# Score masks and maxima moved into the 64x64 matmuls, and a turned normalization, in a decoder block

### What is the reference?

```python
x = transpose(mask, (0, 2, 1))              # mask: normalized x, 32 x 64 x 256; t = 256 tokens
q, k, v = split(x @ w_in.T + b_in, 3)       # 8 heads of 8 channels
scores = einsum('bqhd,bkhd->bhqk', q, k) / sqrt(8)
scores = where(abs(i - j) <= 64, scores, finfo.min)
attn = softmax(scores)
o = einsum('bhqk,bkhd->bqhd', attn, v).reshape(n, t, e)
o = transpose(o @ w_out.T + b_out, (0, 2, 1))
out = einsum('nit,io->not', relu(o) * encodings, w_ct) + b_ct
```

### What does the change do?

The scores' mask is now added in both directions by two 64x64 matmuls with the identity per bank. The maxima, negated and split in three bf16 parts on VectorE, are turned by one matmul and become three more rows of the query stack (51 instead of 48), against rows of ones in the key stack; the `pick` matmuls, `shift` and its copies go. The same part of the split is written to its several places by one transfer with a broadcast source, 6 transfers a tile instead of 12, and the third part later in the step. The weighted output is turned by four transposes, inverted and multiplied on VectorE at [128 x 32] and [128 x 256], and turned back by two. The keys' scores start at unit 6 instead of 5.

```diff
-MAXIMA = 64
-THIRD = 96
-WAY = (0, 1, 2, 0)
-
-ORDER = ((0, 0, 0, 1, 1, 2), (0, 1, 2, 0, 1, 0))
+PARTS = 3
+ONES = ROWS + PARTS
+
+WHERE = ((slice(0, 3), slice(3, 6, 2), slice(4, 5)), (slice(2, 5), slice(1, 6, 4), slice(0, 1)))
...
     LAGS = 6
-    LATE = 5
+    LATE = 6
...
-                for j, done, n in ((0, part0_done, 2 * (i + 1)), (1, part1_done, i + 1), (2, part2_done, i + 1)):
+                def parts(j, done, n):
                     want_alone(sp, done, n, passed)
-                    for qk, order in enumerate(ORDER):
-                        for term in range(TERMS):
-                            if order[term] == j:
-                                sp.dma_start(scratch[s, qk, :, term, :, :], split[:, s, qk, j, :]).then_inc(written[s], 16)
-                want_alone(sp, written[s], 2 * TERMS * 16 * (own + 1), passed)
+                    for qk in range(2):
+                        at = WHERE[qk][j]
+                        m = len(range(6)[at])
+                        sp.dma_start(scratch[s, qk, :, :, at, :].rearrange("x d m t -> (x d) m t"),
+                                     split[:, s, qk, j, :].rearrange("p (o t) -> p o t", o=1).broadcast_to([P, m, D])).then_inc(written[s], 16)
+
+                parts(0, part0_done, 2 * (i + 1))
+                parts(1, part1_done, i + 1)
+            if live(t, 3):
+
+                want_alone(sp, less_copied, t - 3 + 1, passed)
+                s = (s0 - 3) % SLOTS
+                for g in range(2):
+                    sp.dma_start(stack[0][64 * g + ROWS:64 * g + ONES, s, :, :, :].rearrange("j n h (k q) -> j (n h k) q", q=64),
+                                 less_rows[:, s, 64 * g:64 * g + 64]).then_inc(less_in[s], 16)
+            if live(t, 1):
+                i, s = t - 1, (s0 - 1) % SLOTS
+                parts(2, part2_done, i + 1)
+                want_alone(sp, written[s], 6 * 16 * (own + 1), passed)
 
                 want_alone(sp, t_done, BOTH * (i - 2), passed)
                 for qk in range(2):
                     for g in range(2):
                         sp.dma_start(stack[qk][64 * g:64 * g + ROWS, s, :, :, :].rearrange("r n h t -> r (n h) t"),
-                                     scratch[s, qk].rearrange("(x g) m d t -> g (m d) x t", g=2)[g]).then_inc(stacked[s], 16)
+                                     scratch[s, qk].rearrange("(x g) d m t -> g (d m) x t", g=2)[g]).then_inc(stacked[s], 16)
...
-            if live(t, 4):
-
-                i = t - 4
-                for n in range(2):
-                    pool.wait_ge(rden_done, 4 * i + 2 * n + 2)
-                    want(pool, y_done, 2 * i + n - 1)
-                    pool.tensor_tensor(on[:, n, :], oT[:, n, :], rden[:, n, :], ALU.mult).then_inc(on_done, 1)
...
-        def scores(n, b, s, ps, left, right):
-
+        def scores(n, b, s, ps, left, right, rows):
+
+            for g in range(2):
+                half = slice(64 * g, 64 * g + 64)
+                pe.matmul(masked_out(ps[half], b), c["identb_16"][half, half], mask_of(b, half), start=True, stop=False, skip_group_check=True)
             for hp, kb, col, tok, w in units(b):
                 for g in range(2):
-                    r = slice(64 * g, 64 * g + ROWS)
+                    r = slice(64 * g, 64 * g + rows)
                     m = pe.matmul(ps[64 * g:64 * g + 64, col:col + w], left[r, s, n, hp, 64 * kb:64 * kb + 64],
                                   right[r, s, n, hp, tok:tok + w], start=False, stop=False, skip_group_check=True)
...
-            if u == 0 and live(t, 3):
-
-                i, s = t - 3, (s0 - 3) % SLOTS
-                pe.wait_ge(top_bd_done, i + 1)
-
-                want(pe, rden_done, 4 * (i - 1))
-                for qb in range(KB):
-                    for j in (2, 3):
-                        m = pe.matmul(ps_c[32 * j:32 * j + 32, 64 * qb:64 * qb + 64], top_bd[:, s, qb, :], c["ident2"][:],
-                                      start=True, stop=True)
-                m.then_inc(shift_ps, 1)
+            if u == 1 and live(t, 3):
+
+                i = t - 3
+                pe.wait_ge(less2, i + 1)
+
+                pe.wait_ge(v_copied, min(t - 1, TILES))
+                want(pe, x2_done, t - 5)
+                pe.matmul(ps_b[0:PARTS * 32, 0:P], less[:].rearrange("p j r -> p (j r)"), c["identb_16"][:], start=True, stop=True).then_inc(less_turned, 1)
...
-            if u == 7 and live(t, 4):
-
-                i = t - 4
-                pe.wait_ge(oT_copied, 2 * i + 2)
-                if live(t, 3):
-
-                    pe.wait_ge(shift_r, i + 2)
-                pe.matmul(ps_c[:], c["den_rows"][:], oT[:].rearrange("p n t -> p (n t)"), start=True, stop=True).then_inc(den_done, 1)
+            if u in (8, 9) and live(t, 4):
+
+                i, n = t - 4, u - 8
+                pe.wait_ge(oT_copied, 2 * i + n + 1)
+                if n == 0:
+                    want(pe, onT_copied, i)
+                for half in range(2):
+                    m = pe.transpose(ps_c[:, (2 * half + n) * P:(2 * half + n + 1) * P], oT[:, n, half * P:(half + 1) * P], c["ident"][:])
+                m.then_inc(o_turned, 1)
+            if u == 0 and live(t, 5):
+
+                pe.wait_ge(on_done, t - 5 + 1)
+                for half in range(2):
+                    m = pe.transpose(ps_c[:, half * P:(half + 1) * P], on[:, half * P:(half + 1) * P], c["ident"][:])
+                m.then_inc(on_turned, 1)
...
-                for n in range(2):
-                    pe.wait_ge(on_done, 2 * i + n + 1)
-                    pe.matmul(ps_b[64 * n:64 * n + 64, 0:D], c["w_out"][:], on[:, n, :], start=True, stop=True).then_inc(y_done, 1)
+                if live(t, 3):
+                    pe.wait_ge(less_copied, t - 3 + 1)
+                pe.wait_ge(onT_copied, i + 1)
+                pe.matmul(ps_b[:, 0:D], c["w_out"][:], onT[:], start=True, stop=True).then_inc(y_done, 1)
...
-            if u == 11 and live(t, 3):
-                weighted(t - 3, (s0 - 3) % SLOTS, 0)
+            if u == 0 and live(t, 4):
+                weighted(t - 4, (s0 - 4) % SLOTS, 0)
...
-                    ps, b = ps_s[u % 2], u % BANKS
-                    pe.matmul(masked_out(ps, b), c["identb_16"][:], mask_of(b), start=True, stop=False, skip_group_check=True)
-                    scores(u // BANKS, b, s, ps, stack[0], stack[1]).then_inc(s_done, 1)
+                    scores(u // BANKS, u % BANKS, s, ps_s[u % 2], stack[0], stack[1], ROWS).then_inc(s_done, 1)
                 lag, n, b = by_key(t, u)
                 if live(t, lag):
 
                     i, s = t - lag, (s0 - lag) % SLOTS
                     e = BOTH * i + BANKS * n + b
-                    if isinstance(t, int) and t == 3 and n == 0 and b == 0:
-                        pe.wait_ge(band_set, SLOTS)
                     if n == 0 and b == 0:
-                        pe.wait_ge(shift1, 2 * (i + 1))
-                        pe.wait_ge(shift2, i + 1)
+                        pe.wait_ge(less_in[s], 32 * (tile_turn(turn, s0, lag) + 1))
                     want(pe, exp_done, e - 1)
-                    ps = ps_t[b % 2]
-                    for j, (hp, kb, col, tok, w) in enumerate(units(b)):
-                        pe.matmul(ps[:, col:col + w], c["pick_16"][:, n * HP + hp, :], shift[:, s, WAY[kb], tok:tok + w],
-                                  start=(j == 0), stop=False, skip_group_check=True)
-                    scores(n, b, s, ps, stack[1], stack[0]).then_inc(t_done, 1)
+                    scores(n, b, s, ps_t[b % 2], stack[1], stack[0], ONES).then_inc(t_done, 1)
...
-                if u == 2 and live(t, 3):
-                    i, s = t - 3, (s0 - 3) % SLOTS
-
-                    act.wait_ge(shift_r, i + 1)
-                    want(act, shift2, i)
-                    nc.scalar.copy(shift_tail[THIRD:], shift_rest[THIRD:]).then_inc(shift1, 1)
-
-                    want(act, t_done, BOTH * (i - 2))
-                    nc.scalar.copy(shift[MAXIMA:THIRD, s], threefold(shift_rest[MAXIMA:THIRD])).then_inc(shift1, 1)
+                if u == 1 and live(t, 4):
+                    copy_o(t - 4, 0)
+                if u == 1 and live(t, 5):
+
+                    act.wait_ge(on_turned, t - 5 + 1)
+                    want(act, y_done, t - 5)
+                    nc.scalar.copy(onT[:], ps_c[:, 0:D]).then_inc(onT_copied, 1)
...
-            if u == 1 and live(t, 3):
-
-                i, s = t - 3, (s0 - 3) % SLOTS
-                dve.wait_ge(shift0, i + 1)
-                want(dve, shift1, 2 * i)
-                nc.vector.scalar_tensor_tensor(out=shift_rest[MAXIMA:], in0=shift_head[MAXIMA:], scalar=c["less_first"][MAXIMA:],
-                                               in1=ps_c[MAXIMA:, 0:D], op0=ALU.mult, op1=ALU.add).then_inc(shift_r, 1)
...
-            if u == 3 and live(t, 3):
-
-                i, s = t - 3, (s0 - 3) % SLOTS
-                dve.wait_ge(shift1, 2 * i + 1)
-                want(dve, t_done, BOTH * (i - 2))
```

(139 more changed lines are left out.)

### Where does the old version spend its time?

How to read it: one execution, slowest core, us unless ns; L and a number is a source line. 1 busy time by engine, 2 the same in 40 slices (tenths; PEclk the granted TensorE clock), 3 DMA queues, 4 the chain that set the end, 5 groups by cost and what they waited for, 6 DMA issues and landing times. The chain is left out here.

```text
span 624.9 us, 14696 instructions
## 1 busy us (share of the span) xinstructions
PE 580.3 (93%) x5822; PEld 344.0 (55%) x5822; DVE 441.4 (71%) x919; ACT 254.9 (41%) x521; POOL 195.3 (31%) x258
## 2 busy tenths in 40 slices
PE   3789999999878999999999999999999999887888
PEld 1456666666654455555555555555555555443366
DVE  3788898898645657778877887788777863325553
ACT  1133333333720344456545654565456445432300
POOL 4565555555301102123122312231222013363610
PEclk9789999999955579999999999999999999997989
DMA  6500000000045515452445244424443300000012
GB/s 197 179 18 18 10 19 15 12 2 1 22 81 111 107 38 98 90 105 55 87 90 104 58 83 90 105 60 85 86 92 72 61 9 3 0 1 1 0 35 101
DMA packets 65699, 37.48 MB, mean 60 GB/s; under 512 B 7164, under 2 KB 64544, under 8 KB 65632
## 3 DMA queue, kind: packets, MB, share of 16 engines
q1 hardware_dynamic: 65632, 36.56, 26.8%
HBM read 21.85 MB, written 14.68 MB: 58 GB/s over the span
## 5 line engine op out<-in xcount | busy, mean ns | idle before, releaser
L972 DVE TENSOR_REDUCE b_top<-b_ps_s 128x2 f32<-128x384 f32 (+1 forms) x192 | 113.3, 592 | 73.9 <-PE b_ps_s L685 72.7
L847 ACT ACTIVATE b_prob<-b_ps_t 128x384 f32<-128x384 f32 (+1 forms) x192 | 101.1, 527 | 103.1 <-PE b_ps_t L685 98.2
L685 PE MATMUL b_ps_s<-stack 48*64 48x128 bf16 (+1 forms) x1024 | 76.0, 251 | 0.0
L685 PE MATMUL b_ps_t<-stack 48*64 48x128 bf16 (+1 forms) x1024 | 72.8, 242 | 0.0
L802 PE MATMUL b_ps_t<-shift,pick 128*128 128x128 bf16 (+1 forms) x512 | 70.0, 240 | 0.0
L675 POOL TENSOR_TENSOR on<-oT,b_rden 128x256 f32<-128x256 f32 x32 | 23.7, 739 | 144.4 <-DVE b_rden L960 144.4
L960 DVE RECIPROCAL b_rden<-b_ps_c 128x128 f32<-128x128 f32 x64 | 59.8, 943 | 4.8 <-PE b_ps_c L737 4.4
L685 PEld LDWEIGHTS b_ps_s<-stack 48*64 48x64 bf16 x1024 | 35.4, 110 | 35.9 <-issue 20.6
L685 PEld LDWEIGHTS b_ps_t<-stack 48*64 48x64 bf16 x1024 | 34.1, 106 | 27.7 <-issue 21.3
L646 POOL TENSOR_TENSOR split<-rest,split 128x512 bf16<-128x512 f32 x16 | 18.5, 1157 | 89.0 <-ACT split L862 89.0
L802 PEld LDWEIGHTS b_ps_t<-shift,pick 128*128 128x128 bf16 x512 | 29.7, 98 | 27.4 <-issue 4.1
(11 more groups left out here) (177 smaller groups left out, 985.7 us busy)
## 6 DMA issues: line engine op xcount, KB each, us to landing
qk_terms<-split SPq DMA_DIRECT2D x192, 64.0 KB, 2.0
stack<-qk_terms SPq DMA_DIRECT2D x64, 192.0 KB, 4.2
xres<-in_x SPq DMA_DIRECT2D x16, 128.0 KB, 2.1
enc<-in_ctx SPq DMA_DIRECT2D x16, 128.0 KB, 4.8
out<-x_out SPq DMA_DIRECT2D x8, 256.0 KB, 2.1
c_w<-in_w SPq DMA_DIRECT2D x3, 384.0 KB
c_wqk<-in_wqk SPq DMA_DIRECT2D x1, 512.0 KB, 3.8
c_pick<-in_pick SPq DMA_DIRECT2D x1, 512.0 KB
```

The costliest lines, as they stand in the source:

```text
L685: m = pe.matmul(ps[64 * g:64 * g + 64, col:col + w], left[r, s, n, hp, 64 * kb:64 * kb + 64], right[r, s, n, hp, tok:tok + w], start=False ...
L847: nc.scalar.activation(prob[:, n, start[b]:start[b] + cols[b]], ps_t[b % 2][:, 0:cols[b]], ACT.Exp, scale=float(D2) ** -0.5).then_inc(exp_ ...
L972: nc.vector.tensor_reduce(dst, src, AX.X, ALU.max).then_inc(max_done, 1)
```

### How long did it take before?

| | us |
|---|---|
| median of 3 runs (lowest, highest) | 625.08 (624.37, 627.53) |
| profiled execution, its time | 627.0 |
| its span | 624.9 |
| PE busy, matmul | 580.3 |
| DVE busy | 441.4 |
| ACT busy | 254.9 |
| POOL busy | 195.3 |
| DVE reciprocals of 128x128, 64 of 943 ns | 59.8 |
| write of one split part to memory, 64 KB, 192 issues, median to landing | 2.0 |
| load of one stack half, 192 KB, 64 issues, median to landing | 4.2 |

### What was expected?

TensorE's queue was taken to set the step: 15.6 us of its work plus 1.2 of handshakes and stacks gives 16.8 instead of 20.9; 14 steps save 57 us, lag returns about 3, hence 571 us, range 553 to 598.

### What happened to the run time?

Change in run time: -7.7%.

The changed kernel takes 577.06 us (median of 4 runs, 575.36 to 579.0) against 624.73 us of the kernel before: a ratio of 0.9234, 95% interval 0.9183 to 0.9285. That is 48 us less, or 51.2 us less by the spans of the two profiled executions (624.9 and 573.7 us).

The account below looks back on a forecast made before the run.

Parts of the forecast that it names:

- its changes of form: TensorE switching between 128x128 and 64x64 matmuls: about 0.11 us each, four times per unit, twelve units a step; removal saves 6.3 us.
- The rival: The gap is each group's own hand-over, so doubled mask matmuls and transposes cost their saving: 632 us; slower had chance 0.04.
- TensorE's own part of a step: TensorE's need per pipeline step after the change, without handshakes and stack waits: some 15.6 us.
- the twelve units: Mask and score groups on TensorE: 0.53 us per interior unit, 0.64 per edge unit, 6.8 us a step instead of 13.1.
- the rest of the step: TensorE outside the units: 0.8 us saved by swapping denominator and small matmuls for transposes, 1.8 lost re-entering the small form.
- the wait: Addition to TensorE's part of each step for two-bank handshakes and stacks landing in a shorter step: 1.2 us.
- the handshakes of the score banks: Two-bank handshakes, sharing the 1.2 us a step added to TensorE's need with the stacks.
- the stacks' loads: Stacks must land in a shorter step: shares the added 1.2 us; in the slower case each step waits 0.5 us.
- 14 steps of equal saving: The whole pipeline: at 16.8 us a step instead of 20.9, 14 steps save 57 us.
- 3 us given back: Loss from one unit more of lag: about 3 us of the saving.
- VectorE just follows TensorE: VectorE loses 3.8 us of reciprocals plus the shift work, from about 16.5 to 12 us a step, and follows.

### Why was the prediction right, and where its terms were off?

The forecast was 571 us, 553 to 598, with 0.93 on faster: TensorE sets the step, its changes of form go, and the step falls from 20.9 to 16.8 us. Measured: 577.06 us, 48 us less than before.

**The main cause: TensorE no longer changes between its 128x128 and its 64x64 form inside each unit.** (A form is how much of the array one matmul uses; a unit is one bank of scores by query and one by key.) In the kernel before, mask and scores, estimated at 0.107 and 0.16 us for their columns alone, took 0.21 and 0.28 us from start to start; after, all four groups of a unit and their hand-over take 0.59 us instead of 1.04. With the masks alone put back to 128x128 in the changed kernel, it took 617.59 us against 577.06, and its step 20.29 us against 17.90: 85% of the gain was gone. With the masks by query alone made small in the kernel before, it took 607.14 us against 625.31, for the same columns and one instruction more per bank. The Trainium skill has this in "TensorEngine Tiling (Array Packing)", section "Key Properties": changing the tiling mode drains TensorE. The traces agree that a change costs time, and give the price here, 0.08 to 0.12 us each; what the engine does in that time they do not show. Two transposes handed over to a large mask, with no change of form, in 0.22 us, and to a small mask in 0.31.

**The rival, that each group has its own hand-over cost whatever its form, is refuted.** It allowed no gain from the small masks, and they gave 18 us.

**TensorE's own part of a step was forecast at 15.6 us and is 15.7**, the step of 17.90 us less 2.2 us of waits in the trace. With these waits mostly removed the step was 16.45 us, of which 0.86 waits: again 15.6. Two misses cancel in it: the twelve units, forecast at 6.8 us, take 7.4 (eight of 0.59 and four of 0.67 us), and the rest of the step, forecast at 8.8 us, takes 8.3.

**The mis-sized term was the wait, 1.2 us a step in the forecast and 2.2 measured, and it was not where I put it.** I named the handshakes of the score banks, of which there are two of a kind, and the stacks' loads. TensorE waits for the maxima's rows: 0.98 us for ScalarE's copy of them, which stands behind two other copies and a split part, 0.90 us for their transfer, which stands behind the split's writes, and 0.36 us for the router's copy. The kernel with that copy and transfer moved forward lost both waits and took 567.95 us. There the stacks' loads, which I had feared, became a wait after all, twice in the early steps (3.7 and 3.1 us). So the step came to 17.9 us and not 16.8, and the intervals between projections saved 47 us, not 57.

**That the total came so close is partly luck.** The forecast took 14 steps of equal saving and 3 us given back; at the 2.85 us a step measured in the steady steps (20.75 less 17.90) that sum gives 588 us. What made up for it was not in the sum: the first five intervals between projections shrank by 3.6 us each, with a granted clock of 0.76 against 0.50 from 175 to 225 us, and the end got shorter instead of longer.

**The end was forecast 3 us longer for the later keys and came out 7.9 us shorter** (153.0 to 145.1 us after the last projection), since the last tiles' scores and normalization also got cheaper: with the old normalization put back this stretch took 154.5 us, and with the large masks put back 149.6. The first projection came 3.7 us later, which I did not foresee. Setting the key stacks to one takes GpSimd 5.22 us in the first attention, from 33.69 us on, and the traces show most of the delay there: VectorE waits for a norm's factor that GpSimd computes behind it. In the kernel after:

```profile
43.09 1.12 DVE L396 TENSOR_SCALAR z<-xres,mv,rstd 128x256 f32<-128x256 f32 x1 [2.25 <-POOL rstd L174]
```

In the kernel before, the same instruction (L396) starts at 41.31 us without a wait, and the first attention's steps run 2.6 us later from here on in the kernel after, though they ran 0.45 us earlier until then. No run without this setting was made.

**That VectorE just follows TensorE, as forecast, was only half the story.** The reciprocals were not on the path in steady steps before, but with the old normalization put back in the changed kernel it took 600.62 us against 577.06: 0.84 us more per late step, the rest in the early steps and the end. There they stood closer together than in the kernel before, so this may overstate them.

**The halved writes were given nothing in the forecast.** In the kernel before they are worth nothing (624.65 us against 624.13). In the changed kernel, twelve writes cost 39.8 us: the rows of the maxima go out later, TensorE waits 2.3 us a step for them instead of 0.9, and the granted clock averages 0.92 instead of 1.00. The three undone parts cost 40.5, 23.6 and 39.8 us, more than the whole 48 us together: they do not add. The writes show it: they cost nothing where TensorE waits for no transfer, and much where it waits for one in every step.

### What carries over to other kernels?

Price a matmul group from start to start and compare it with its columns at the granted clock; where groups of different form alternate and the difference is constant, make them one form, even with more instructions. Then list what new operand comes late in the faster loop, and issue its copy and its transfer first in their queues. A part that gives nothing alone can be what a larger change lives on, so its worth is to be measured in the kernel it belongs to.

### What did the runs show that was not expected?

A wait of about 2 us in every step cost more than itself. With twelve writes TensorE was busy for 1.06, 1.96, 1.01 and 0.87 us of four stretches of 2 us, the granted clock then fell from 1.00 to 0.52, and the step grew by 2.6 us where the wait for the rows grew by 1.4.

In the queue, two writes took nearly the same time whether they carried 64 or 192 KB each. The queue's timeline of the changed kernel with twelve writes, the third part in two transfers of 64 KB:

```profile
357.61 0.85 SPq L624 DMA_DIRECT2D qk_terms<-split  x2
```

And of the one with the maxima's rows first, the first part in two transfers of 192 KB, three copies of 64 KB in each:

```profile
305.64 0.92 SPq L624 DMA_DIRECT2D qk_terms<-split  x2
```

Longer rows are no price of an issue, since they span waits for later parts: the changed kernel's row of 4.50 us for its first four writes spans the making of the second part. I had read 0.66 us an issue from such a row (7.97 us for twelve) and expected twelve writes to send the maxima's rows out 2 us later; they went out 1.1 us later.
